# A zero row stored first, queries laid out twice, first tiles copied one at a time, and store rows set early

## The chip, the cores and the metric

The kernel runs on one core of a Trainium2 chip. The metric is the device time of one launch in microseconds (us). The trace comes from one profiled execution; its times count from the start of its span.

## What is computed

Four images of 16 x 16 places with 192 channels go through four residual blocks; each block normalises its input first. Blocks A, B and D are mixtures of experts, C is attention with relative positions.

```python
x = x + A(_ln_c(x))        # 8 experts, 2 chosen, width 512, plus a shared gated layer
t = t + B(_ln_t(t))        # 8 experts, 1 chosen, width 768
x = x + Cn(_ln_c(x))       # 12 heads of 16, over the 256 places of an image
t = t + D(_ln_t(t))        # 8 experts, 2 chosen, width 768

# in Cn:
rel_h = einsum('bhwc,hkc->bhwk', r_q, Rh)   # by the query's row
rel_w = einsum('bhwc,wkc->bhwk', r_q, Rw)   # by the query's column
attn = attn + rel_h[..., :, None] + rel_w[..., None, :]
out = softmax(attn) @ v
```

## The kernel before

The program is written out engine by engine: each of SyncE (SP), GpSimd (POOL), ScalarE (ACT), TensorE (PE) and VectorE (DVE) has a function with its instructions in order, and semaphores hold them together. So an engine runs exactly what stands there in that order, and an instruction that waits holds up all behind it on the same engine or queue.

**Stages A, B and D.** The 1024 tokens, 8 tiles of 128, are normalised into `xn`, which SP stores to `x_rows` in DRAM (`store_xn`). Row 0 of `x_rows` is a row of zeros, from which empty places of a tile are fetched; in the kernel before, SP stores it (semaphore `pad_row`, L352) behind all weights of stage A and ahead of `store_xn`. `route` on VectorE works out who goes to which expert; GpSimd's `place_tokens` (L492, L495) makes an operand of it, TensorE's `table` (L772) multiplies it out, and VectorE turns the result into the rows to fetch and to store and the experts of each tile. GpSimd waits for `pad_row` ahead of `place_tokens(A)`. In stage A, TensorE's `shared_up(5)` to `shared_up(7)` (L866, L868) and the shared output (L902) stand behind `table(A)`.

Then the tiles of 128 sorted tokens follow: 20 in A, 12 in B, 20 in D. Each half of a tile has its own expert. For tile j:

- GpSimd's `fetch(j)` copies the rows (L506) and issues an indirect DMA (L509); four tiles are in flight.
- TensorE transposes the tile (`tile_xt`, L783 to L786), VectorE copies it out (`take_channels`, L1260).
- VectorE copies the two experts' first layers into the tile's own buffers (`take_layer`, four copies at L1255). `first_layers` does this for tiles 0 and 1, one after the other, before anything else of the tiles.
- TensorE multiplies (`up`, L807), ScalarE applies gelu (L622), TensorE multiplies (`down`, L822 and L824), VectorE adds the bias into `y` (L1282).
- GpSimd's `store(j)` waits for `y`, copies the rows (L517), and issues an indirect DMA to `y_rows` (L519). Its rows stand between the fetches on GpSimd: `fetch(j + 4)`, `store(j)`.

When the last stores have landed, SP loads `y_rows` back (L371) and the next block's normalisation starts.

**Stage C.** TensorE makes the queries (`query_block`, L927) and VectorE copies them into `q_rel` (L1354). `rel_block(0, g)` multiplies them with the row positions and `rel_block(1, g)` with the column positions, 16 products of 128 columns each (L948). In `q_rel` a token's number is (image, y, x), x fastest, so the queries of one row lie side by side and those of one column 16 elements (64 bytes) apart. VectorE copies the row products out (L1360); of the column products, two groups go out on ScalarE (L684) and two on VectorE (L1365), both with 16 elements from one written element to the next. TensorE's other three `key_block`s and the first two `value_block`s follow. SP spills queries, both products and half of the keys to DRAM (L396), waits for all four spills, and loads them back in another layout (`augment`, L416 and L417). `scores` (L996) waits for that load.

`keep_warm` (L730) is a run of products of an identity matrix, whose results nobody reads.

Of the kernel before, what the change touches and what calls it, by code (L numbers as in the profile page):

```python
# [19 lines left out]
BATCH, SIDE, C = 4, 16, 192  # L20
TOKENS = BATCH * SIDE * SIDE
NT = TOKENS // P
CH = C // 2
# [7 lines left out]
HALF = TOKENS // 2  # L31
# [11 lines left out]
DEPTH = 4  # L43
# [6 lines left out]
def build(nc, a, out):  # L50
# [5 lines left out]
    with ExitStack() as ctx:  # L56
# [3 lines left out]
        def sem(name):  # L60
            return ctx.enter_context(nc.semaphore(name))
# [78 lines left out]
        def carve(words, rows, *dims):  # L140

            n = 1
            for d in dims:
                n *= d
            at = taken.get(words.tensor.name, 0)
            assert at + n <= words.shape[1], (words.tensor.name, at, n)
            taken[words.tensor.name] = at + n
            ap = words[0:rows, at:at + n]
            if len(dims) == 1:
                return ap  # L150
            names = "abcd"[:len(dims)]
            return ap.rearrange(f"p ({' '.join(names)}) -> p {' '.join(names)}", **dict(zip(names, dims)))
# [30 lines left out]

        q_rel = carve(w1_words, CH, 3, 2, TOKENS)
        k_all = carve(w1_words, CH, 2, TOKENS)
        xnt = carve(w2_words, CH + 1, 2, TOKENS)
        rel = [carve(w2_words, CH, SIDE, CH) for _ in "hw"]
        wqkv = carve(w2_words, CH + 1, 2, 3 * C)
# [77 lines left out]
        def moved(s, j):  # L266

            u = j % DEPTH
            earlier = {"A": (), "B": (A,), "D": (A, B)}[s.name]
            return 16 * (sum(in_buffer(e.tiles, u) for e in earlier) + j // DEPTH + 1)  # L270
# [20 lines left out]
            sem(f"attn_{n}") for n in (  # L291
                "xt_ps", "xt", "q_ps", "q", "k_ps", "k", "relh_ps", "relh", "relw_ps", "relw", "v_ps", "v", "spilled",
                "v_pad", "s_ps", "max", "max_ps", "less", "t_ps", "exp", "o_ps", "o", "sum_ps", "over", "wide", "over_ps", "norm", "out_ps", "added"))
        c_spilled_late = sem("attn_spilled_late")
        c_aug = [sem(f"attn_aug{r}") for r in range(RING)]
        stored_out = sem("stored_out")
        block = ctx.enter_context(nc.Block())
# [26 lines left out]
        def _(sp):  # L324
            def load_gate(s, name):
                w = a[name]
                rows = CH * 2
                sp.dma_start(s.gate[0:CH, :, :], w[0:rows, :].rearrange("(c p) e -> p c e", p=CH)).then_inc(s.gate_in, 16)
                if s.gate_rows > CH:
                    sp.dma_start(s.gate[CH:CH + 1, 1, :], w[rows:rows + 1, :]).then_inc(s.gate_in, 16)  # L330

            load_gate(A, "gate_a")
            for dst, w in ((sw1, "sw1"), (sw3, "sw3")):
                sp.dma_start(dst[0:CH, :, :], a[w][0:C, :].rearrange("(c p) f -> p c f", p=CH)).then_inc(shared_in, 16)
                sp.dma_start(dst[CH:CH + 1, 1, :], a[w][C:C + 1, :]).then_inc(shared_in, 16)
# [11 lines left out]
            load_experts(A, "fc1", "fc1_b", "fc2", "fc2_b")  # L347
            load_gate(B, "gate_b")
            load_gate(D, "gate_d")

            sp.wait_ge(zeros_ready, 1)
            sp.dma_start(x_rows[0:1, :], zeros[0:1, 0:C]).then_inc(pad_row, 16)  # L352

            def by_token(rows, k, g):

# [86 lines left out]
        def _(pool):  # L442
# [56 lines left out]
            def tiles(s):  # L499

                def fetch(j):
                    u, row_set = j % DEPTH, j + tiles_before[s.name] + 1
                    pool.wait_ge(s.row_of, 1)
                    if j >= DEPTH:
                        pool.wait_ge(s.tile_xt_ps, j - DEPTH + 1)
                    pool.tensor_copy(fetch_row[u][:, :], row_of[:, j:j + 1]).then_inc(fetch_row_set, 1)  # L506
                    pool.wait_ge(s.in_rows, 16 * GROUPS * s.choices)
                    pool.wait_ge(fetch_row_set, row_set)
                    pool.indirect_dma_start(  # L509
                        out=xs[u], out_offset=None, in_=x_rows,  # L510
                        in_offset=bass.IndirectOffsetOnAxis(fetch_row[u][:, :], 0)).then_inc(tile_x[u], 16)

                def store(j):
                    u, row_set = j % DEPTH, j + tiles_before[s.name] + 1
                    pool.wait_ge(s.row_of, 2)
                    pool.wait_ge(s.y, j + 1)
                    pool.tensor_copy(store_row[u][:, :], back_row_of[:, j:j + 1]).then_inc(store_row_set, 1)  # L517
                    pool.wait_ge(store_row_set, row_set)
                    pool.indirect_dma_start(  # L519
                        out=y_rows, out_offset=bass.IndirectOffsetOnAxis(store_row[u][:, :], 0),  # L520
                        in_=y[u], in_offset=None).then_inc(stored[u], 16)

                for j in range(DEPTH):
                    fetch(j)
                for j in range(s.tiles):
                    if j + DEPTH < s.tiles:
                        fetch(j + DEPTH)
                    store(j)
# [69 lines left out]
        def _(act):  # L598
# [74 lines left out]
            def key_block(i):  # L673
                n = QKV_ORDER[i]
                act.wait_ge(c_k_ps, i + 1)
                act.activation(k_all[:, n // 2, HALF * (n % 2):HALF * (n % 2) + HALF], k_banks[i][0:CH, :], ACT.Copy,
                               scale=HD ** -0.5).then_inc(c_k, 1)

            key_block(0)
            for g in range(2):  # L680
                act.wait_ge(c_relw_ps, g + 1)
# [36 lines left out]
        def _(pe):  # L718
# [223 lines left out]
                last.then_inc(c_v_ps, 1)  # L942

            def rel_block(i, g):
                by_place = q_rel[:, 0].rearrange("p h (b y x) -> p h b y x", b=BATCH, x=SIDE)
                for at in range(4 * g, 4 * g + 4):
                    src = by_place[:, :, :, at, :] if i == 0 else by_place[:, :, :, :, at]
                    last = pe.matmul((relh_banks, relw_banks)[i][g][0:CH, (at % 4) * P:(at % 4 + 1) * P], rel[i][:, at, :], src,  # L948
                                     start=True, stop=True)
                last.then_inc((c_relh_ps, c_relw_ps)[i], 1)  # L950
# [17 lines left out]

            pe.wait_ge(rel_ready, 2)
            pe.wait_ge(c_q, 4)  # L970
            for g in range(4):
                rel_block(0, g)
            for g in range(4):
# [140 lines left out]
        def _(dve):  # L1114
# [131 lines left out]
            def take_layer(s, j, u, first):  # L1246

                for half in range(2):
                    dve.reg_load(tile_expert[u][half], expert_of[0:1, ds(2 * j + half, 1)])
                if not first:  # L1250
                    dve.wait_ge(s.h_ps, 2 * j - 2)
                for half in range(2):
                    e = dve.snap(tile_expert[u][half], min_val=0, max_val=E - 1)
                    for c, rows in ((0, P), (1, REST + 1)):
                        dve.tensor_copy(s.tile_w[u][half][0:rows, c, :],  # L1255
                                        s.w_in[0:rows, c, ds(e, 1), :].rearrange("p o f -> p (o f)"))

            def take_channels(s, j, u):
                dve.wait_ge(s.tile_xt_ps, j + 1)
                dve.tensor_copy(xt[u], tile_x_ps[u]).then_inc(s.tile_xt, 1)  # L1260

            def first_layers(s):

                dve.wait_ge(s.expert_of, 1)
                dve.wait_ge(s.weights, 16 * WEIGHT_LOADS)
                for u in range(2):
                    take_layer(s, u, u, True)

            def experts(s):
                def step(j, u, first, left):  # L1270
                    for half in range(2):
                        dve.reg_mov(y_expert[half], tile_expert[u][half])
                    if left >= 2:
                        take_layer(s, j + 2, u, False)
                        take_channels(s, j + 2, u)
                    dve.wait_ge(s.y_ps, j + 1)
                    if j >= DEPTH:
                        dve.wait_ge(stored[j % DEPTH], moved(s, j - DEPTH))
                    for half in range(2):
                        rows = slice(half * SEG, (half + 1) * SEG)  # L1280
                        e = dve.snap(y_expert[half], min_val=0, max_val=E - 1)
                        last = dve.tensor_tensor(y[j % DEPTH][rows, :], y_banks[u][rows, 0:C],  # L1282
                                                 s.bias[rows, ds(e, 1), :].rearrange("p o c -> p (o c)"), ALU.add)
                    last.then_inc(s.y, 1)

                for u in range(2):
                    take_channels(s, u, u)
                step(0, 0, True, 2)
                step(1, 1, True, 2)
                for j in range(2, s.tiles - 3):  # L1290
                    step(j, j % 2, False, 2)
                for u in range(3):
                    step(s.tiles - 3 + u, (s.tiles - 3 + u) % 2, False, 2 - u)
# [195 lines left out]
```

## Time and profile before

| | |
|---|---|
| median of 3 runs (lowest to highest) | 536.48 us (533.63 to 541.35) |
| the profiled execution's own time | 538.85 us |
| its span | 537.1 us |
| mean granted TensorE clock, share of full | 0.96 |
| busy: TensorE, its weight load, VectorE, GpSimd, ScalarE | 483.4, 409.7, 291.2, 185.1, 165.8 us |
| HBM read and written | 42.66 and 12.98 MB |

The span's time less the busy time is what an engine waited or idled. A busy TensorE need not be a fast one: its granted clock has two levels, 1.2 and 2.4 GHz, shown as 0.50 and 1.00, and every product takes twice as long at the lower one. Line numbers in rows are those of the kernel before.

### The profile page before, as it was taken

The numbers are of one execution on the slowest core, as the hardware profiler recorded it, in microseconds if no ns is written. First come the engines' busy times: TensorE is split into PE (matmuls) and PEld (weight loads), VectorE is DVE, ScalarE is ACT, GpSimd is POOL, SyncE is SP. The second block draws the span as 40 slices with busy tenths as digits, with TensorE's granted clock in tenths as the row PEclk, the third lists the DMA queues.
The fourth block names the chain that finished last, engine by engine and source line by source line (L and its number), as shares of the span: only waits on it lengthen the run. The fifth ranks groups of instructions, "written<-read, shape, count | busy, mean of one in ns | idle before, by whom it ended". The sixth has DMA issues, their size and how long they took to land.

```text
span 537.1 us, 18294 instructions
## 1 busy us (share of the span) xinstructions
PE 483.4 (90%) x7560; PEld 409.7 (76%) x7560; DVE 291.2 (54%) x747; ACT 165.8 (31%) x284; POOL 185.1 (34%) x306
## 2 busy tenths in 40 slices
PE   6969998999998799998999999998795999999970
PEld 6535887988987799997685766665695999999960
DVE  5451366676476465652632656553458455656544
ACT  2303043443211144345112243333111343443410
POOL 5413046676312535532530001000205355545430
PEclk9988999999999799998998999998999899999995
DMA  8991057677151101112135399960020111111105
GB/s 257 277 270 29 1 169 219 203 209 206 41 148 56 38 18 47 42 25 78 40 118 167 97 230 237 242 150 0 29 90 16 32 40 40 41 45 43 34 29 177
DMA packets 48005, 56.81 MB, mean 106 GB/s; under 512 B 5293, under 2 KB 39727, under 8 KB 47922
## 3 DMA queue, kind: packets, MB, share of 16 engines
q1 hardware_dynamic: 41700, 44.54, 31.4%
q0 software_dynamic: 4992, 10.23, 6.7%
q8 instruction: 61, 1.00, 0.8%
q10 hardware_dynamic: 1232, 0.89, 0.6%
q14 instruction: 20, 0.16, 0.1%
HBM read 42.66 MB, written 12.98 MB: 104 GB/s over the span
## 4 chain that ended last, share of the span: by engine, by line
PE 68%; DVE 10%; DMA 8%; SPq 6%; issue 4%; POOL 3%; DVEq 0%; ACT 0%; POOLq 0%
PE bank L807 21%; PE bank L822 14%; PE bank L996 5%; DMA gather<-x_rows,fetch_row 4%; PE bank L1019 4%; PE bank L927 3%; SPq L343 2%; PE bank L1034 2%; PE bank L783 2%; PE bank L948 2%; PE bank L902 2%; PE bank L786 2%; PE bank L730 2%; PE bank L1057 2%; POOL y_rows L519 1%
## 5 line engine op out<-in xcount | busy, mean ns | idle before, releaser
L807 PEld LDWEIGHTS bank<-xt,arena 128*64 128x64 f32 (+1 forms) x3712 | 123.9, 141 | 4.4 <-DVE xt L1260 2.8
L807 PE MATMUL bank<-xt,arena 128*64 128x64 f32 (+1 forms) x3712 | 125.3, 224 | 2.2 <-DVE xt L1260 2.2
L622 ACT ACTIVATE hidt<-bank 128x384 f32<-128x384 f32 (+1 forms) x104 | 46.7, 449 | 138.8 <-PE bank L807 134.7
L1255 DVE COPY arena<-w 128x768 f32 (+1 forms) x128 | 64.3, 563 | 14.8 <-issue 8.4
L824 PE MATMUL bank<-arena,hidt 128*64 128x192 f32 x384 | 72.4, 326 | 0.0
L822 PE MATMUL bank<-w,hidt 128*64 x384 | 72.4, 326 | 0.0
L519 POOL DMA_INDIRECT y_rows<-gather,store_row x52 | 61.4, 1181 | 23.4 <-POOL store_row L517 21.7
L730 PE MATMUL bank<-ident 128*128 128x128 f32 x480 | 62.9, 289 | 6.5 <-POOL token_at L479 4.0
L509 POOL DMA_INDIRECT gather<-x_rows,fetch_row x52 | 54.1, 1040 | 39.8 <-POOL fetch_row L506 38.7
L730 PEld LDWEIGHTS bank<-ident 128*128 128x128 f32 x480 | 59.3, 202 | 7.1 <-POOL token_at L479 4.0
L1282 DVE TENSOR_TENSOR gather<-bank,w_bias 64x192 f32<-64x192 f32 x64 | 22.7, 355 | 58.3 <-PE bank L824 57.8
L822 PEld LDWEIGHTS bank<-w,hidt 128*64 128x64 f32 x384 | 47.8, 137 | 5.5
L633 ACT ACTIVATE arena<-w 128x1152 f32 x32 | 37.2, 1164 | 36.3 <-DVE expert_of L1226 20.1
L824 PEld LDWEIGHTS bank<-arena,hidt 128*64 128x64 f32 x384 | 47.8, 137 | 0.0
L694 ACT ACTIVATE arena<-bank 128x512 f32<-128x512 f32 x48 | 26.0, 595 | 42.3 <-PE bank L1019 42.3
L1379 DVE TENSOR_REDUCE arena<-bank 128x2 f32<-128x512 f32 x48 | 31.0, 687 | 11.7 <-PE bank L996 11.7
L517 POOL COPY store_row<-back_row_of 128x1 int32<-128x1 int32 x52 | 11.2, 215 | 72.5 <-DVE gather L1282 72.5
L824 PE MATMUL bank<-xn,hidt 128*64 128x192 f32 x160 | 32.4, 326 | 0.0
L822 PE MATMUL bank<-arena,hidt 128*64 x160 | 32.4, 326 | 0.0
L586 POOL COPY arena<-arena 128x256 f32<-128x256 f32 x12 | 4.8, 400 | 76.2 <-DVE arena L1390 76.2
L1260 DVE COPY xt<-bank 128x256 f32<-128x256 f32 x52 | 22.1, 425 | 16.0 <-PE bank L786 15.5
L783 PE MATMUL bank<-ident,gather 128*64 128x128 f32 x104 | 21.0, 284 | 9.3 <-DMA gather<-x_rows,fetch_row 8.8
(180 smaller groups left out, 801.1 us busy)
## 6 DMA issues: line engine op xcount, KB each, us to landing
w<-in_w_b SPq DMA_DIRECT2D x8, 576.0 KB
w<-in_w_d SPq DMA_DIRECT2D x8, 576.0 KB
x_rows<-xn SPq DMA_DIRECT2D x20, 192.0 KB, 2.6
arena<-in_fc SPq DMA_DIRECT2D x8, 384.0 KB
w<-in_w_b SPq DMA_DIRECT2D x8, 384.0 KB
w<-in_w_d SPq DMA_DIRECT2D x8, 384.0 KB
xn<-y_rows SPq DMA_DIRECT2D x12, 192.0 KB, 3.2
q_rows<-w SPq DMA_DIRECT2D x3, 768.0 KB, 4.3
```

What stands on the lines that cost most here:

```text
L509: pool.indirect_dma_start(out=xs[u], out_offset=None, in_=x_rows, in_offset=bass.IndirectOffsetOnAxis(fetch_row[u][:, :], 0)).then_inc(til ...
L519: pool.indirect_dma_start(out=y_rows, out_offset=bass.IndirectOffsetOnAxis(store_row[u][:, :], 0), in_=y[u], in_offset=None).then_inc(stor ...
L622: act.activation(hidt[u][:, n * per:(n + 1) * per, :], h_ps[u][n][:, 0:per * P].rearrange("p (k t) -> p k t", t=P), ACT.Gelu).then_inc(s.h ...
L633: act.activation(s.tile_out[j % 2], s.w_out[:, ds(e, 1), :, :].rearrange("p o k c -> p (o k) c"), ACT.Copy).then_inc(tile_out_in, 1)
L730: pe.matmul(scratch[:, 0:P], ident[:, :], ident[:, :], start=True, stop=True)
L783: pe.matmul(dst[0:SEG, 0, :], src[:, 0:SEG], ident[:, :], start=True, stop=True)
L807: last = pe.matmul(h_ps[u][n][g * SEG:(g + 1) * SEG, k * P + half * SEG:k * P + (half + 1) * SEG], s.tile_w[u][half][0:rows, c, f:f + SEG] ...
L822: pe.matmul(y_banks[u][0:SEG, 0:C], hidt[u][:, k, 0:SEG], s.w_out[:, ds(e, 1), k, :], start=(k == 0), stop=(k == s.chunks - 1))
L824: last = pe.matmul(y_banks[u][SEG:P, 0:C], hidt[u][:, k, SEG:P], s.tile_out[u][:, k, :], start=(k == 0), stop=(k == s.chunks - 1))
L996: last = pe.matmul(s_banks[(first + h) % 3][:, n * HW:(n + 1) * HW], q_ring[s % RING][rows, p, n * P:(n + 1) * P], k_ring[s % RING][rows, ...
L1255: dve.tensor_copy(s.tile_w[u][half][0:rows, c, :], s.w_in[0:rows, c, ds(e, 1), :].rearrange("p o f -> p (o f)"))
L1379: dve.tensor_reduce(neg_max[s % 2][:, i // 2, :, 64 * (i % 2) + 3 * HD], s_banks[h % 3].rearrange("p (n k) -> p n k", n=QT), AX.X, ALU.max ...
```

## The change

Four edits, which do not depend on each other.

1. SP stores the zero row right behind the first gate weights, ahead of all other weights.
2. ScalarE copies the queries out of their PSUM banks a second time, into `q_by_column`, where a token's number is (image, x, y). `rel_block(1, g)` reads that copy, in which the queries of one column lie side by side. TensorE waits for all four copies ahead of the first `rel_block`, since the row products go to the banks that the queries were in.
3. `first_layers` copies only tile 0's layers; tile 1's come after tile 0's `take_channels`.
4. GpSimd's `store(j)` copies the rows first and then waits for `y`. From tile 4 on it first waits for `stored[u]` of tile j - 4, whose DMA reads the same row buffer.

```diff
             load_gate(A, "gate_a")
+            sp.wait_ge(zeros_ready, 1)
+            sp.dma_start(x_rows[0:1, :], zeros[0:1, 0:C]).then_inc(pad_row, 16)
...
             load_gate(D, "gate_d")
-
-            sp.wait_ge(zeros_ready, 1)
-            sp.dma_start(x_rows[0:1, :], zeros[0:1, 0:C]).then_inc(pad_row, 16)
...
                     pool.wait_ge(s.row_of, 2)
-                    pool.wait_ge(s.y, j + 1)
+                    if j >= DEPTH:
+                        pool.wait_ge(stored[u], moved(s, j - DEPTH))
                     pool.tensor_copy(store_row[u][:, :], back_row_of[:, j:j + 1]).then_inc(store_row_set, 1)
                     pool.wait_ge(store_row_set, row_set)
+                    pool.wait_ge(s.y, j + 1)
                     pool.indirect_dma_start(
...
+            for i in range(4):
+                n = QKV_ORDER[i]
+                act.wait_ge(c_q, i + 1)
+                act.activation(q_by_column[:, n // 2, HALF * (n % 2):HALF * (n % 2) + HALF].rearrange("p (b x y) -> p b y x", x=SIDE, y=SIDE),
+                               q_banks[i][0:CH, :].rearrange("p (b y x) -> p b y x", x=SIDE, y=SIDE), ACT.Copy).then_inc(c_q_by_column, 1)
             key_block(0)
...
-                by_place = q_rel[:, 0].rearrange("p h (b y x) -> p h b y x", b=BATCH, x=SIDE)
+                by_place = (q_rel[:, 0], q_by_column)[i].rearrange("p h (b y x) -> p h b y x", b=BATCH, x=SIDE)
                 for at in range(4 * g, 4 * g + 4):
-                    src = by_place[:, :, :, at, :] if i == 0 else by_place[:, :, :, :, at]
+                    src = by_place[:, :, :, at, :]
...
             pe.wait_ge(c_q, 4)
+            pe.wait_ge(c_q_by_column, 4)
...
-                for u in range(2):
-                    take_layer(s, u, u, True)
+                take_layer(s, 0, 0, True)
...
-                for u in range(2):
-                    take_channels(s, u, u)
+                take_channels(s, 0, 0)
+                take_layer(s, 1, 1, True)
+                take_channels(s, 1, 1)
```

On SP's queue, the end of stage A's weights in the kernel before: the zero row (`gather` is the memory that holds the zeros) stands behind both later gates and just ahead of the stores of `xn`.

```order
L328 DMA gateb<-in_gate_b 96x2x8
L330 DMA gateb<-in_gate_b 1x8
L328 DMA gated<-in_gate_d 96x2x8
L330 DMA gated<-in_gate_d 1x8
L352 DMA x_rows<-gather 1x192
L363 DMA x_rows<-xn 128x2x192 x8
```

The start of the same queue in the changed kernel:

```order
L329 DMA gatea<-in_gate_a 96x2x8
L335 DMA x_rows<-gather 1x192
L337 DMA arena<-in_sw 96x2x512
L338 DMA arena<-in_sw 1x512
L337 DMA arena<-in_sw 96x2x512
L338 DMA arena<-in_sw 1x512
```

The zero row is the second DMA now, and what stood behind it (the stores of `xn`) follows the gates directly.

On VectorE, the start of stage D's tiles before, from the last copy of tile 0's layers on (`arena` holds the tiles' own layers, `w` all experts, `bank` the transposed tile):

```order
L1255 COPY arena<-w 65x768
L1249 TENSOR_LOAD expert_of x2
L1253 ISA
L1255 COPY arena<-w 128x768
L1255 ISA
L1255 COPY arena<-w 65x768
L1253 ISA
L1255 COPY arena<-w 128x768
L1255 ISA
L1255 COPY arena<-w 65x768
L1260 COPY xt<-bank 128x256 x2
```

The same place in the changed kernel:

```order
L1263 COPY arena<-w 65x768
L1268 COPY xt<-bank 128x256
L1257 TENSOR_LOAD expert_of x2
L1261 ISA
L1263 COPY arena<-w 128x768
L1263 ISA
L1263 COPY arena<-w 65x768
L1261 ISA
L1263 COPY arena<-w 128x768
L1263 ISA
L1263 COPY arena<-w 65x768
L1268 COPY xt<-bank 128x256
```

Tile 0's `xt` went ahead of tile 1's four layer copies; tile 1's stayed behind them.

On ScalarE, the start of stage C before (`arena,own_pair` are the positions, then the transposed tokens, a key block, column products and the other key blocks):

```order
L665 ACTIVATE w<-arena,own_pair 96x256 x12
L670 ACTIVATE w<-bank 96x2x128 x8
L676 ACTIVATE w<-bank 96x512
L684 ACTIVATE w<-bank 96x4x64 x4
L676 ACTIVATE w<-bank 96x512 x3
```

And in the changed kernel:

```order
L667 ACTIVATE w<-arena,own_pair 96x256 x12
L672 ACTIVATE w<-bank 96x2x128 x8
L684 ACTIVATE w<-bank 96x2x16x16 x4
L678 ACTIVATE w<-bank 96x512
L691 ACTIVATE w<-bank 96x4x64 x4
L678 ACTIVATE w<-bank 96x512 x3
```

The four copies of the queries came in between the tokens and the first key block.

## Rows read from the trace of the kernel before

**Rows 1.** The page's chain that ended last, by engine, shares of the span.
```profile
PE 68%; DVE 10%; DMA 8%; SPq 6%; issue 4%; POOL 3%; DVEq 0%; ACT 0%; POOLq 0%
```

**Rows 2.** Timeline of GpSimd, stage A: start, length, work, idle time before and releaser.
```profile
36.56 0.73 POOL L492 TENSOR_TENSOR tile_w<-tile_w,token_tile 128x320 bf16<-128x320 f32 x1 [14.81 <-DMA x_rows<-gather]
...
40.85 1.22 POOL L509 DMA_INDIRECT gather<-x_rows,fetch_row  x1 [1.16 <-DMA x_rows<-xn]
```

**Rows 3.** Timeline of VectorE, the last operand of the table in stage A.
```profile
31.24 1.22 DVE L1209 TENSOR_TENSOR hidt<-place_no,slot_place 128x1024 bf16<-128x1024 f32 x1
```

**Rows 4.** Timeline of TensorE, the table of stage A.
```profile
38.11 0.69 PE L772 MATMUL bank<-tile_w,hidt 128*128 128x40 bf16 x16 [4.13 <-POOL tile_w L495]
```

**Rows 5.** Chain of waits behind that table: start, length, what.
```profile
38.80 1.89 PE bank L866 x2
...
45.01 0.86 PE bank L866 x2
...
51.89 10.40 PE bank L902 x64
```

**Rows 6.** TensorE by window: length, busy (products), granted clock, DMA share, GB/s.
```profile
38.00:39.00 1.00, 0.89 (x17) 0.50 0.61 203
...
250.00:251.00 1.00, 1.00 (x7) 0.50 0.28 98
...
280.00:281.00 1.00, 1.00 (x7) 0.50 0.02 8
```

**Rows 7.** Chain of waits, start of stage C.
```profile
264.45 6.88 PE bank L927 x16
271.33 10.45 PE bank L948 x64
281.78 7.53 PE bank L927 x12
...
292.82 1.11 PE bank L996 x8
```

**Rows 8.** Timeline of VectorE, start of stage C: the last query copy, the last column product.
```profile
269.65 0.69 DVE L1354 COPY w<-bank 96x512 f32<-96x512 f32 x1 [1.03 <-PE bank L927]
...
281.82 1.01 DVE L1365 COPY w<-bank 96x256 f32<-96x256 f32 x2 [0.73 <-PE bank L948]
```

**Rows 9.** Timeline of ScalarE, the first column product.
```profile
276.60 1.02 ACT L684 ACTIVATE w<-bank 96x256 f32<-96x256 f32 x2 [4.64 <-PE bank L948]
```

**Rows 10.** Timeline of SP's queue: the spill of the keys, the first load back.
```profile
285.85 0.30 SPq L396 DMA_DIRECT2D k_rows<-w  x1
288.81 0.30 SPq L416 DMA_DIRECT2D arena<-q_rows  x1
```

**Rows 11.** Timeline of TensorE, the end of stage B.
```profile
249.02 9.85 PE L730 MATMUL bank<-ident 128*128 128x128 f32 x72 [2.48 <-DVE w L1349]
```

**Rows 12.** Timeline of VectorE, start of stage D's tiles.
```profile
410.65 4.03 DVE L1255 COPY arena<-w 128x768 f32 x8 [0.84 <-DVE expert_of L1226]
414.60 0.40 DVE L1260 COPY xt<-bank 128x256 f32<-128x256 f32 x1
```

**Rows 13.** Timeline of TensorE, start of stage D's tiles.
```profile
415.06 1.97 PE L807 MATMUL bank<-xt,arena 128*64 128x64 f32 x48 [1.62 <-DVE xt L1260]
```

**Rows 14.** Timeline of TensorE, start of stage B's tiles.
```profile
180.49 0.39 PE L783 MATMUL bank<-ident,gather 128*64 128x128 f32 x1 [2.79 <-DMA gather<-x_rows,fetch_row]
```

**Rows 15.** Timeline of GpSimd: the last store of stage D, the first of stage A.
```profile
521.17 0.18 POOL L517 COPY store_row<-back_row_of 128x1 int32<-128x1 int32 x1 [0.29 <-DVE gather L1282]
521.85 0.98 POOL L519 DMA_INDIRECT y_rows<-gather,store_row  x1 [0.49 <-POOL store_row L517]
...
72.97 1.50 POOL L519 DMA_INDIRECT y_rows<-gather,store_row  x1 [0.52 <-POOL store_row L517]
```

**Rows 16.** Timeline of VectorE, layer copies beside that first store.
```profile
72.48 1.43 DVE L1255 COPY arena<-arena 128x512 f32 x4 [0.36 <-PE bank L807]
```

**Rows 17.** Who waited for whom, tiles of stage A: total us, times, longest.
```profile
POOL store_row L517 <- DVE gather L1282: 12.8, 6, 5.7
```

More of the change, by code:

```diff
@@ L185, in build @@
         k_all = carve(w1_words, CH, 2, TOKENS)
+        q_by_column = carve(w1_words, CH, 2, TOKENS)
         xnt = carve(w2_words, CH + 1, 2, TOKENS)
@@ L293, in build @@
                 "v_pad", "s_ps", "max", "max_ps", "less", "t_ps", "exp", "o_ps", "o", "sum_ps", "over", "wide", "over_ps", "norm", "out_ps", "added"))
-        c_spilled_late = sem("attn_spilled_late")
+        c_spilled_late, c_q_by_column = sem("attn_spilled_late"), sem("attn_q_by_column")
         c_aug = [sem(f"attn_aug{r}") for r in range(RING)]
```

## The prediction

> **What bounds the kernel now.** I read the page's chain first: 68% of the span is TensorE, 10% VectorE, 8% DMA [rows 1]. So what TensorE does while it is the last to end counts, and so do the places where it waits; an edit on GpSimd or ScalarE is worth only what TensorE gets of it. The timelines of the four places that the edits touch come next, and the granted clock beside them, because a wait of TensorE is often paid twice: once as idle time, and once more at the lower clock that follows it. After the idle 4.13 ahead of stage A's table [rows 4] the clock is 1.2 GHz [rows 6], and the products behind take 1.89 where the same pair takes 0.86 later [rows 5]. After the idle 2.48 behind stage B's tiles [rows 11] it is 1.2 GHz too [rows 6]. And it falls once with no idle time at all: at 280, in the middle of the products with the column positions [rows 6, 7].
>
> **Zero row first.** GpSimd's first operand of the table stood idle for 14.81 until the zero row had landed, and started at 36.56 [rows 2]; TensorE's table waited 4.13 for it and started at 38.11 [rows 4], so TensorE had been free at 33.98. With the zero row second in SP's queue that wait goes. What is late next? The table's other operand is done on VectorE at 31.24 + 1.22 = 32.46 [rows 3]. GpSimd's two operations need about 1.5 (0.73 for one [rows 2]) and can start when their input is there, which is before that VectorE operation; even at twice their length they end ahead of 33.98. So TensorE goes on without a pause: 4.13. Then the clock: from 38.80 to 51.89 six shared products of two halves run, twelve pairs of 0.86 at 2.4 GHz, 10.3; they took 13.09 [rows 5]. Without the pause the clock stays up, another 2.8. **Together 6.9**, and it reaches the end, since TensorE is busy from there through the shared output, 51.89 to 62.29 [rows 5]. The first tiles' fetches don't come earlier: they wait for the stores of `xn` and start at 40.85 [rows 2]. The tiles are wanted after the shared output, then at 62.29 - 6.9 = 55.4 at the earliest, 14 behind that, so the cover holds. The new place costs one DMA issue, 0.3 as the key spill's [rows 10], ahead of weights that TensorE needs much later: nothing. Bounds: 4.1 (the clock falls anyway) to 7.2.
>
> **Queries by column.** The four copies of column products start 1.74 apart, from 276.60 on ScalarE to 281.82 on VectorE [rows 8, 9]: that is one group of four products. Four groups make 6.97 of L948's 10.45, so the row products, of the same size, take 3.48 [rows 7]. They differ in what they read: side by side, or every 16th element. Read side by side, the columns take 3.48 too: TensorE saves 3.5. The key blocks behind take 7.53 for three, the four blocks before 6.88, so 5.16 for three at 2.4 GHz: another 2.4 if the clock no longer falls, as it didn't in the row products [rows 6, 7]. TensorE is then 5.9 earlier.
>
> The price is four copies on ScalarE and TensorE's wait for them. ScalarE has nothing else there until the first key block. The last query block is copied by VectorE until 269.65 + 0.69 = 270.34 [rows 8]; then ScalarE's fourth copy runs. The nearest row is a write with the same 16-element step, two of 256 elements in 1.02 [rows 9]; so it ends by 271.4, and TensorE's products began at 271.33 [rows 7]: 0.1 late. Bounds 0 and 1.
>
> But `scores` doesn't wait for TensorE alone. The last column product is out at 281.82 + 1.01 = 282.83 [rows 8]; the spills of it and of the keys follow, the loads back start at 288.81 [rows 10], and the scores at 292.82 [rows 7]. In the changed kernel the first column group is ready at 271.4 + 3.48 + 0.87 = 275.8, ScalarE copies two groups until 277.8, VectorE the others from 277.5 until 279.5: 3.3 earlier. The keys come at 278.4 + 1.72 (a quarter of 6.88) and a copy of 0.6, 280.7, 5.1 earlier than 285.85 [rows 10], but their spill queues behind that of the column products. I take the 6.0 between the last copy and the loads back as unchanged, so the DMA chain gains 3.3 and becomes the bound; TensorE would stand ready 2.4 ahead of it. **3.3**; bounds 3.3 less a fall of the clock in that new pause (below), and 5.1 if the two spills overlap.
>
> **First tile's layers.** In stage D VectorE copies eight pieces in 4.03 and only then takes tile 0, at 414.60; TensorE waited 1.62 for that since its transposes [rows 12, 13]. With tile 1's half of the copies behind, layer 0 is done at 412.7, before the transposes end at 413.44 (415.06 - 1.62), so the wait is what the copy takes, 0.40 and some 0.1 around it: **1.1** saved. Layer 1 (2.0) then runs from 414 to 416.2, beside `up` of tile 0's first half, 1.97 [rows 13], and tile 1's transposes, so it is not missed. Bounds 0 and 2.1 (the pause being shorter, the clock may stay up; that is worth at most half of 1.97). In stage B it is worth nothing: TensorE waited 2.79 for the gather itself until 180.49 [rows 14], and eight copies would have been the wait only if they had been longer. In stage A layer copies take 1.43 [rows 16] and stand ready long before; layer 1 goes beside tile 0's `up` now: 0, at worst 0.5 late.
>
> **Store rows early.** At a stage's end the last store's row copy starts at 521.17 and its DMA at 521.85 [rows 15]. The copy and its semaphore now pass before `y` is there: 0.68 saved, 0.45 if the DMA's own preparation still follows the wait. The next block waits for that landing, so it counts in full in A, B and D: 3 x 0.6 = **1.8** (1.3 to 2.0). The new wait, for the store four tiles back, holds up the row copy, the store and the fetches queued behind them on GpSimd, and through those TensorE; it bites only if a store lands later than four tiles on, so I cost it at nothing.
>
> Within stage A it could count more, since a fetch queued behind a store may be late. GpSimd found `y` missing six times [rows 17]; six times 0.68 would be 4.1. I count nothing: the first such store took 1.50, from 72.97 to 74.47, and VectorE's four layer copies ran from 72.48 to 73.91 [rows 15, 16], where a store with no copies beside it took 0.98 [rows 15]. It looks as if the store cannot end until 0.56 behind the copies, whenever it starts. Issued at 72.3, it has the same copies beside it, and the fetch behind it starts at 74.5 as before.
>
> The Trainium skill, "SBUF — State Buffer", section "SBUF: two separate sides", says that while VectorE copies fp32 from SBUF to SBUF, GpSimd cannot write the descriptors of its DMAs; by that the store gives 0 within stage A, without it up to 4.1.
>
> **Sum.** 6.9 + 3.3 + 1.1 + 1.8 = 13.1. The profiled execution's own time is 538.85, 2.4 above the median of the runs, so 525.8 on its scale and 536.48 - 13.1 = **523.4** as a median.
>
> **Rivals.**
> *The clock falls in the new pause of stage C.* TensorE idles about 2.4 there, as much as the 2.48 after which the clock was low [rows 6, 11]. Then the first scores take twice their 1.11 [rows 7], and what follows is slower for some us; stage A's fall cost 2.8. I put it at 1.1 to 2.8 and the time at 525.5. For it: the length of the pause. Against: the same fall in stage D may go away, so the two nearly offset each other.
> *More comes back*: the early stores do help stage A's fetches (2 of the 4.1), the spills overlap (1.8), stage D's clock holds (1.0): 518.6. Against it stands the 1.50 of that store.
> *The zero row is not what the table waits for*, because GpSimd's operands come late for another reason. Then 6.9 is lost: 530.3. The row names the zero row as the releaser, and the sequence of SP explains it.
> *Slower: ScalarE's copies hold up TensorE.* All four must be done before the first row product. They run one after another from about 264.5 on, when the first query block is done [rows 7]; the 13.1 is gone when the last ends 13.1 behind 271.4, which needs (271.4 + 13.1 - 264.5) / 4 = 5.0 each, and at 7.7 each the kernel takes 547. The row of the same kind says 1.0 [rows 9].
>
> **How the numbers follow.** Forecast 523.4 with a chance of 0.50; clock in the pause 0.21; more comes back 0.20; zero row not the cause 0.06; slower 0.03. A change of 2%, 10.7 us, is about what a measurement of this kernel can tell from none. The forecast lies 2.4 beyond that, so most of its half is faster; of the clock case about a third. Faster 0.76, within 2% 0.21, slower 0.03. The range goes from all upper bounds (7.2 + 5.1 + 2.1 + 2.0 and part of 4.1, about 19) to the lower ones (the prologue's 3.3 less 2.8, D nothing, stores 1.3, about 8.5), 517.5 to 528.0, and one us more at each end for the scatter of the runs: 516.5 to 529.0.
>
> **What would show it.** The table of stage A starting at 34 with no idle ahead of it and granted clock 1.00 behind; L948's successor taking 7.0 for both kinds of products, key blocks 5.2; scores starting 3 to 4 earlier relative to those products, with TensorE idle before them and a DMA as the releaser; the idle ahead of stage D's first `up` at 0.5; y to store DMA about 0.15 to 0.35 at each stage's end; tile to tile times of stage A as before. Wrong would make it a fourth query copy that ends well after 271.4, or a table still waiting for GpSimd.

## The result, and the profile after

| | before | changed |
|---|---|---|
| median (lowest to highest), 14 runs each | 537.46 us (531.87 to 545.79) | 529.50 us (524.13 to 535.69) |
| ratio, 95% interval | | 0.9863 [0.9825, 0.9902] |
| span of the profiled execution | 537.1 us | 533.9 us |
| its own time | 538.85 us | 535.69 us |

The changed kernel is 8.0 us faster by the medians (9.2 by the means): a gain, but under 2%, and 5 us short of the 13.1 that was forecast. Medians here and below are over all runs; ratios leave out, for each kernel, the runs that are more than 1.5% above its fastest. The profiled execution of the changed kernel is 6.2 above its median. It has two stalls of TensorE in stage A, 1.34 and 3.25, with the clock low for some 7 behind the second; experiment 4 looks into those.

In the rows of the changed kernel `scores` is L1004, the table L779, `keep_warm` L737, the position products L955, `up` L814. The page's chain by engine, as in [rows 1]: the 6% of SP's queue (SPq) has gone to 0.

```profile
PE 71%; DVE 10%; DMA 10%; issue 4%; POOL 3%; ACT 1%; SPq 0%; DVEq 0%; POOLq 0%
```

Stage A, GpSimd's timeline: the table's first operand now waits for VectorE instead of the zero row and starts 8.5 earlier than in [rows 2]. The first fetch starts at 39.43, 1.4 earlier.

```profile
28.09 0.73 POOL L492 TENSOR_TENSOR tile_w<-tile_w,token_tile 128x320 bf16<-128x320 f32 x1 [5.59 <-DVE tile_w L1211]
...
39.43 1.22 POOL L509 DMA_INDIRECT gather<-x_rows,fetch_row  x1 [3.73 <-DMA x_rows<-xn]
```

The chain of waits there, for [rows 4, 5]: the table follows TensorE's other work with nothing between, the pairs behind it take 0.86 from the start, and the shared output begins at 44.92 instead of 51.89, 6.97 earlier.

```profile
34.11 0.40 PE bank L779 x16
...
35.46 0.86 PE bank L875 x2
...
44.92 10.40 PE bank L909 x64
```

Start of stage C, TensorE's timeline, for [rows 7]. The 64 position products take 7.20 (10.45 before), the three key blocks 5.32 (7.53). Then TensorE waits 1.92 for the loads of the keys.

```profile
264.61 7.04 PE L934 MATMUL bank<-w 96*96 96x512 f32 x16
271.87 7.20 PE L955 MATMUL bank<-w 96*96 96x128 f32 x64 [0.23 <-ACT w L684]
278.91 5.32 PE L934 MATMUL bank<-w 96*96 96x512 f32 x12
...
286.68 1.05 PE L737 MATMUL bank<-ident 128*128 128x128 f32 x8
289.66 1.67 PE L1004 MATMUL bank<-arena 48*128 48x256 f32 x8 [1.92 <-DMA arena<-k_rows]
292.12 2.08 PE L1004 MATMUL bank<-arena 48*128 48x256 f32 x8 [0.79 <-DVE arena L1387]
```

The price is in the second and third of these windows (busy shares of TensorE, its weight load, VectorE, ScalarE and GpSimd, then the granted clock, DMA share, GB/s): the clock is 1.2 GHz from about 290 to 300, and the scores take 1.67 and 2.08 instead of 1.11.

```profile
288.00:289.00 1.00, 0.00 (x0) 0.00 (x0) 0.00 (x0) 0.00 (x0) 0.00 (x0) 1.00 0.66 201
291.00:292.00 1.00, 0.33 (x2) 0.00 (x0) 0.63 (x2) 0.00 (x0) 0.00 (x0) 0.50 0.66 192
299.00:300.00 1.00, 1.00 (x5) 0.91 (x5) 0.00 (x0) 0.00 (x0) 0.00 (x0) 0.50 0.00 0
301.00:302.00 1.00, 1.00 (x12) 0.82 (x10) 1.00 (x3) 0.00 (x0) 0.00 (x0) 1.00 0.00 0
```

Stage D, TensorE's first `up`, for [rows 13]: 0.54 of idle time ahead of it instead of 1.62, and the 48 products take 1.62 instead of 1.97, with the clock at 2.4 GHz.

```profile
413.72 1.62 PE L814 MATMUL bank<-xt,arena 128*64 128x64 f32 x48 [0.54 <-DVE xt L1268]
```

The stores on GpSimd, for [rows 15]: the row copy of the last store of stage D is done early, but the DMA still starts 0.77 behind `y` (518.16); before it was 0.81 (`y` at 521.04). The first store of stage A begins 0.81 behind its `y` (65.16) and takes 1.55 beside the layer copies.

```profile
65.97 1.55 POOL L521 DMA_INDIRECT y_rows<-gather,store_row  x1 [5.96 <-DVE gather L1289]
...
517.97 0.19 POOL L518 COPY store_row<-back_row_of 128x1 int32<-128x1 int32 x1
518.93 0.98 POOL L521 DMA_INDIRECT y_rows<-gather,store_row  x1 [0.77 <-DVE gather L1289]
```

### The profile page after: what moved, and what is told of

Read it like the earlier page. It is cut to its first block, busy times and chain, and to the rows that moved or that the text cites. A ratio compares the mean times of both kernels' runs of the same rounds, so it can differ in the third digit from the quotient of the medians.

```text
span 533.9 us, 18338 instructions
## 1 busy us (share of the span) xinstructions
PE 479.9 (90%) x7560; PEld 409.4 (77%) x7560; DVE 290.7 (54%) x747; ACT 169.9 (32%) x288; POOL 186.8 (35%) x306
## 4 chain that ended last, share of the span: by engine, by line
PE 71%; DVE 10%; DMA 10%; issue 4%; POOL 3%; ACT 1%; SPq 0%; DVEq 0%; POOLq 0%
PE bank L814 21%; PE bank L829 14%; DMA gather<-x_rows,fetch_row 6%; PE bank L1004 5%; PE bank L1027 4%; PE bank L873 3%; PE bank L737 3%; PE bank L875 3%; PE bank L1042 2%; PE bank L790 2%; PE bank L909 2%; PE bank L793 2%; PE bank L934 2%; POOL y_rows L521 2%; PE bank L1065 2%
## 5 line engine op out<-in xcount | busy, mean ns | idle before, releaser
L814 PE MATMUL bank<-xt,arena 128*64 128x64 f32 (+1 forms) x3712 | 124.8, 224 | 4.3 <-issue 3.2
L814 PEld LDWEIGHTS bank<-xt,arena 128*64 128x64 f32 (+1 forms) x3712 | 123.2, 140 | 6.7 <-issue 3.4
L737 PE MATMUL bank<-ident 128*128 128x128 f32 x480 | 62.9, 289 | 6.5 <-POOL token_at L479 4.0
L737 PEld LDWEIGHTS bank<-ident 128*128 128x128 f32 x480 | 59.3, 202 | 7.1 <-POOL token_at L479 4.0
L831 PE MATMUL bank<-xn,hidt 128*64 128x192 f32 x160 | 33.7, 336 | 0.0
L829 PE MATMUL bank<-arena,hidt 128*64 x160 | 33.7, 336 | 0.0
L1004 PE MATMUL bank<-arena 48*128 48x256 f32 x192 | 28.7, 419 | 3.1 <-DMA arena<-k_rows 1.9
```

Source lines behind the costliest of these rows:

```text
L737: pe.matmul(scratch[:, 0:P], ident[:, :], ident[:, :], start=True, stop=True)
L814: last = pe.matmul(h_ps[u][n][g * SEG:(g + 1) * SEG, k * P + half * SEG:k * P + (half + 1) * SEG], s.tile_w[u][half][0:rows, c, f:f + SEG] ...
L829: pe.matmul(y_banks[u][0:SEG, 0:C], hidt[u][:, k, 0:SEG], s.w_out[:, ds(e, 1), k, :], start=(k == 0), stop=(k == s.chunks - 1))
L831: last = pe.matmul(y_banks[u][SEG:P, 0:C], hidt[u][:, k, SEG:P], s.tile_out[u][:, k, :], start=(k == 0), stop=(k == s.chunks - 1))
L1004: last = pe.matmul(s_banks[(first + h) % 3][:, n * HW:(n + 1) * HW], q_ring[s % RING][rows, p, n * P:(n + 1) * P], k_ring[s % RING][rows, ...
```

## Experiments

Single runs of one kernel scatter by 5 to 16 us, so a time alone decides little below some 3 us; stretches of the traces decide the rest. Fourteen executions of twelve kernels left a trace, counting before and changed. "With" and "without" below sort those fourteen by whether an edit is in them.

### 1. Each edit alone

Four kernels, each the kernel before with one edit; they share 23 runs of the kernel before, median 538.72.

Zero row:

```diff
             load_gate(A, "gate_a")
+            sp.wait_ge(zeros_ready, 1)
+            sp.dma_start(x_rows[0:1, :], zeros[0:1, 0:C]).then_inc(pad_row, 16)
```

> The kernel before with the zero row alone stored ahead of the weights. Theory (the zero row was the whole cause of TensorE's idle 4.13 us ahead of the first routing table and of the half clock behind it): first up product some 6.9 us earlier, time about 6.9 us below the kernel before, about 530. Rival (something else keeps the prologue of A, and the changed kernel's earlier start came from another edit): no difference.

Median 532.94, 5.8 lower; ratio 0.9886 [0.9829, 0.9943]. TensorE's timeline has the table at 33.84 with no idle time:

```profile
33.84 0.56 PE L771 MATMUL bank<-tile_w,hidt 128*128 128x40 bf16 x16
```

The first `up` of stage A comes at 64.14 to 65.48 in the four traces without the edit and at 57.24 to 58.13 in the ten with it: by the means 7.0. The theory holds.

Queries by column:

```diff
-                    src = by_place[:, :, :, at, :] if i == 0 else by_place[:, :, :, :, at]
+                    src = by_place[:, :, :, at, :]
...
+                act.activation(q_by_column[:, ...].rearrange("p (b x y) -> p b y x", ...), q_banks[i]..., ACT.Copy)
```

> The kernel before with the queries laid out by column alone. Theory formed from the changed kernel's trace (the first scores come 3.5 us earlier, but a pause of about 1.9 us opens in front of them, the granted clock falls to 0.50 for about 10 us and gives it back): time within 2 us of the kernel before, the scores' pause in the trace and their first products at half clock. Rival (the prediction's sum; the clock fall in the changed kernel came with its other edits): about 3.3 us faster.

Median 535.46, 3.3 lower, but of six runs between 529.15 and 545.16; ratio 0.9863 [0.9788, 0.9939]. The trace has the pause, and here the clock held through it (TensorE's timeline, then a window):

```profile
292.27 1.13 PE L1003 MATMUL bank<-arena 48*128 48x256 f32 x8 [1.74 <-DMA arena<-k_rows]
294.23 1.13 PE L1003 MATMUL bank<-arena 48*128 48x256 f32 x8 [0.82 <-DVE arena L1386]
```

```profile
296.00:297.00 1.00, 1.00 (x8) 1.00 (x7) 0.69 (x2) 0.00 (x0) 0.00 (x0) 1.00 0.58 145
```

So the fall doesn't follow in every execution. In the one traced here the theory missed; the time can't tell it from the rival.

First tile's layers:

```diff
-                for u in range(2):
-                    take_layer(s, u, u, True)
+                take_layer(s, 0, 0, True)
...
+                take_layer(s, 1, 1, True)
+                take_channels(s, 1, 1)
```

> The kernel before with the first tile's layers and tokens in front of the second's alone. Theory: worth something only in stage D, where TensorE's idle 1.62 us ahead of the first up product and the half clock behind it go: 1.1 to 2.6 us faster. Rival (the gain in D was an accident of when the clock fell): 1.1 us or less, and the up products of D still at 0.50.

Median 539.71 over twelve runs (531.19 to 544.35), 1.0 higher; ratio 0.9896 [0.9845, 0.9947]. The time tells nothing. The traces do: from the end of stage C's projection to stage D's first `up` there are 27.99 to 28.01 in the six without the edit and 26.76 to 26.91 in the eight with it, 1.1 less. The clock behind it is a second part: stage D from there to its last `y` takes 104.40 to 104.44 in all eight, and without the edit 104.40 three times and 105.98 three times (before, zero row alone, and one below), when the clock fell.

Store rows early:

```diff
                     pool.tensor_copy(store_row[u][:, :], back_row_of[:, j:j + 1]).then_inc(store_row_set, 1)
                     pool.wait_ge(store_row_set, row_set)
+                    pool.wait_ge(s.y, j + 1)
                     pool.indirect_dma_start(
```

> The kernel before with the store rows written early alone. Theory formed from the changed kernel's trace (GpSimd spends about 0.77 us between the last wait and the store's DMA, whether the copy of the row stands there or not): no difference, 0 to 0.3 us, and the last store of D still about 0.8 us behind the last y. Rival (the prediction's term): 1.8 us faster, the last store's DMA 0.2 to 0.3 us behind y.

Median 540.23 over twelve runs, 1.5 higher; ratio 1.0021 [0.9982, 1.0060]. GpSimd's timeline at the end of stage D, whose last `y` is done at 523.71:

```profile
523.52 0.19 POOL L518 COPY store_row<-back_row_of 128x1 int32<-128x1 int32 x1
524.48 0.98 POOL L521 DMA_INDIRECT y_rows<-gather,store_row  x1 [0.77 <-DVE gather L1284]
```

The copy is out of the way and the 0.77 remain. The edit brings nothing that these times show: 0.04 at the end of stage D.

At the end of stage A it had even less to win. There the last `y` is done at 143.94, and GpSimd is still busy with the store before. In the kernel before:

```profile
144.44 0.19 POOL L517 COPY store_row<-back_row_of 128x1 int32<-128x1 int32 x1
144.91 0.99 POOL L519 DMA_INDIRECT y_rows<-gather,store_row  x1 [0.28 <-POOL store_row L517]
```

The DMA starts 0.97 behind `y` before and 0.92 in the changed kernel (143.87, 144.79). At the end of stage B it is 0.81 and 0.76.

### 2. Whose are the 0.77?

```diff
                     pool.wait_ge(s.y, j + 1)
+                    pool.memset(y_seen[:, :], 0)
                     pool.indirect_dma_start(
```

> The changed kernel with one tiny memset on GpSimd that takes the wait for y in front of each store, so that the store's DMA itself waits for nothing. Theory (an indirect DMA that waits begins 0.77 us behind the last wait's end, one that finds its waits fulfilled 0.28 us behind the instruction before it): the last store begins 0.5 to 0.6 us behind the last y, 0.2 us per stage won, nothing that a time can show. Rival (the 0.77 us belong to the DMA wherever the wait stands): 0.77 us or more from y to the store. Also a further look at the pause ahead of the first scores.

One run, 532.13. GpSimd's timeline around the same store; the last `y` is done at 514.03:

```profile
514.15 0.10 POOL L522 MEMSET y_seen<- 128x1 int32 x1
514.82 0.98 POOL L523 DMA_INDIRECT y_rows<-gather,store_row  x1 [0.57 <-issue]
```

GpSimd sees `y` after 0.12. The DMA, which now waits for nothing, still starts 0.57 behind the memset and 0.79 behind `y`. The rival holds for the time: 0.76 to 0.81 pass from `y` to the store in all three arrangements, so copy and semaphore in [rows 15] only ran inside a time that stays. It comes with the wait, though, and not with every indirect store: the last store of stage A, whose `y` was there already, starts 0.28 behind its row copy. What GpSimd does in this time no row shows.

### 3. Filling the pause, and leaving the columns out

Three kernels with the same eleven runs of the kernel before, median 538.66: the changed kernel again, the same without the queries by column, and the same with the pause filled:

```diff
             value_block(1)
-            keep_warm(4, bank[1])
+            keep_warm(10, bank[1])
```

> The changed kernel again, for a second look at the pause ahead of the first scores and as the partner of the others of this call. Theory: 8 to 10 us faster than the kernel before; the pause is there again (1.7 to 2.0 us, released by the loads of key rows), with or without the clock fall behind it. Rival (what the first trace lost there was the pause itself): first scores at half clock again.

> The changed kernel with the column products reading the queries by row again, as before. Theory (the columns bring 3.3 us to the first scores and lose part of it in some executions): 0 to 3 us slower than the changed kernel beside it, no pause ahead of the first scores. Rival (the columns bring what the prediction says in every execution): 3.3 us slower. Rival (they bring nothing in all): equal.

> The changed kernel with ten warming products instead of four between the first value blocks and the first scores: at 0.26 us each they fill about 1.6 us of the 1.9 us pause that the changed kernel's trace has there. Theory (in some executions the granted clock falls in that pause and takes up to 4.5 us, in others it doesn't): clock 1.00 through the first scores, which begin no later, and a median 1.5 to 4 us below the changed kernel run beside it. Rival (the clock fall in the one trace was chance and not the pause's): no difference to the changed kernel, within 1 us.

| | median of six | ratio to before |
|---|---|---|
| changed kernel again | 529.50 | 0.9830 [0.9790, 0.9869] |
| without the columns | 529.80 | 0.9829 [0.9791, 0.9868] |
| pause filled | 526.34 | 0.9763 [0.9720, 0.9807] |

The columns as changed bring nothing that these times show. With the pause filled the kernel is 3.2 below the changed kernel and 3.5 below the one without the columns. TensorE's timelines say why. The changed kernel again, with the pause and the slow scores behind it:

```profile
285.96 2.01 PE L1004 MATMUL bank<-arena 48*128 48x256 f32 x8 [1.77 <-DMA arena<-k_rows]
288.76 2.08 PE L1004 MATMUL bank<-arena 48*128 48x256 f32 x8 [0.79 <-DVE arena L1387]
```

Without the columns: slow position products and key blocks, no pause, fast scores.

```profile
265.94 10.61 PE L949 MATMUL bank<-w 96*96 96x128 f32 x64
276.38 8.06 PE L928 MATMUL bank<-w 96*96 96x512 f32 x12
...
286.89 1.05 PE L731 MATMUL bank<-ident 128*128 128x128 f32 x8
287.88 1.13 PE L997 MATMUL bank<-arena 48*128 48x256 f32 x8
```

Pause filled: 0.39 of it is left, and the scores are fast.

```profile
280.89 2.39 PE L737 MATMUL bank<-ident 128*128 128x128 f32 x20
283.67 1.13 PE L1004 MATMUL bank<-arena 48*128 48x256 f32 x8 [0.39 <-DMA arena<-k_rows]
285.62 1.13 PE L1004 MATMUL bank<-arena 48*128 48x256 f32 x8 [0.82 <-DVE arena L1387]
```

Stage C of all fourteen traces in three stretches: from the first query block to the first scores, from there to the last scores, and on to the end of the projection.

| | to the scores | scores | to the end | mean of the sum |
|---|---|---|---|---|
| five without columns | 30.41 to 31.26 | 71.87 to 71.89 | 22.26 to 24.88 | 125.5 |
| three with columns and four warming products, clock fell | 27.06 to 27.22 | 76.31 to 77.31 | 20.83 to 20.84 | 124.6 |
| one such, clock held (columns alone) | 29.65 | 71.84 | 20.84 | 122.3 |
| five with columns and ten warming products | 27.02 to 27.29 | 71.84 to 72.17 | 20.84 to 22.41 | 121.0 |

(The 29.65 has its first query blocks at 1.2 GHz; the other two stretches are the ones to compare.) The scores come 3.6 earlier, and the fall in the pause takes 4.4 to 5.4 of the scores' stretch. In those three traces the last stretch kept its clock, which is worth some 1.6; it did so in two traces without the fall, too (20.84 in both), so that the fall gives this back is not shown. The clock held in all five traces with ten warming products. With four warming products the columns are worth 1.5 at the end of stage C (125.5 less 124.0, the mean of all four), with ten 4.5. So the theory holds: in three of four traces the fall in the pause costs more in the scores' stretch than the 3.6 that the columns bring, and filling the pause wins about 3 us.

### 4. Do layers and store rows stall stage A?

Between the first `up` of stage A and that of stage B the traces lay far apart: 116.97, 117.38 and 117.62 in before, zero row and columns, 118.69 to 124.31 in the seven others to that point. All those seven had stalls of TensorE in the middle of a series of products, with no releaser that the profile shows. Here is the changed kernel's longest, on TensorE's timeline, and a window behind it, at 1.2 GHz:

```profile
126.96 0.51 PE L814 MATMUL bank<-xt,arena 128*64 128x64 f32 x11
130.71 1.34 PE L814 MATMUL bank<-xt,arena 128*64 128x64 f32 x21 [3.25 <-issue]
```

```profile
134.00:135.00 1.00, 1.00 (x22) 1.00 (x20) 0.65 (x3) 0.32 (x1) 0.00 (x0) 0.50 0.00 0
```

Since exactly the kernels with layers or store rows had them, I took these two edits for the cause. Four kernels, all with zero row, columns and ten warming products, with and without each of the two; the short diffs are those of experiment 1.

> The kernel before with the zero row and the columns, and ten warming products ahead of the first scores; without the layers and the store rows. Theory (TensorE's stalls of 1 to 3 us in the middle of a product series of stage A, seen in all seven traces of kernels with the layers or the store rows and in none of the three without, come with those two edits): no such stall, first up product of A to that of B about 117.5 us, time equal to or below that of the kernel with both. Rival (the stalls are chance, an instruction packet that lands late behind weights): stalls here too. By the forecast's terms alone 1.1 us slower than with the layers.

> As the one without layers and store rows, with the layers added. Theory: a stall of 1 to 3 us in A, 119 to 122 us from the first up product of A to that of B, and 1.1 us won in D: 0 to 3 us slower than without. Rival (chance): 1.1 us faster than without.

> As the one without layers and store rows, with the store rows early added. Theory: a stall of 1 to 3 us in A and nothing won anywhere: 1 to 4 us slower than without. Rival (chance): equal.

> The changed kernel with ten warming products again (layers and store rows both in), as the partner of the other three. Theory: a stall of 1 to 3 us in A as in its first trace, clock 1.00 through the first scores, about 526. Rival (chance): equal to the one without both, less 1.1 us for D.

| | median | longest stall in A | first `up` of A to that of B |
|---|---|---|---|
| neither | 530.49 (12 runs) | 3.20 | 126.17 |
| layers | 527.74 (6) | 2.02 | 121.82 |
| store rows | 528.43 (6) | 2.56 | 121.62 |
| both | 526.28 (6) | none | 115.96 |

The kernel before has a median of 540.42 over 17 runs beside these. The theory fell: the kernel with neither edit has the long stall, on TensorE's timeline

```profile
133.47 1.34 PE L812 MATMUL bank<-xt,arena 128*64 128x64 f32 x21 [3.20 <-issue]
```

and the one with both has none. The kernel with both is, moreover, the one with the pause filled in experiment 3, whose trace had a stall of 1.65 and 119.67 in the last column: the same program, with and without. So the stalls, in ten of fourteen traces, belong to the execution; whether an edit makes them likelier, so few traces can't tell. I take them for a good part of the scatter from run to run. The ratios of these four to the kernel before (0.9914 [0.9850, 0.9979], 0.9838 [0.9690, 0.9986], 0.9890 [0.9780, 1.0001], 0.9884 [0.9786, 0.9981]) overlap, so the order of the medians settles nothing about the two edits.

The changed kernel with ten warming products, run twice, has medians of 526.34 and 526.28. The changed kernel, run twice as well and once beside the first of these, has 529.50 both times. So filling the pause is a further gain, and by the medians that kernel is 12 to 14 us faster than the one before; its ratios, 0.9763 and 0.9884, say 2.4% and 1.2%.

## Why the prediction was wrong

| term | forecast | in the traces |
|---|---|---|
| zero row | 6.9 | 7.0 |
| queries by column | 3.3 | 3.6 at the scores, about 1.5 at the end of stage C |
| first tile's layers | 1.1 | 1.1, and 1.6 more in some executions |
| store rows early | 1.8 | 0.04 to 0.05 per stage end, 0.1 |
| sum | 13.1 | 9.7 to 10.5 |

The last column compares means of traces with and without; the 10.5 puts half of the 1.6 in for the layers, since the fall was there in three of six traces without them and in none of eight with them. The 14 runs of each kernel differ by 9.2 in the mean and 8.0 in the median. What is left between these sums and the 8.0 and 9.2 is less than the longest stall of stage A, 3.25. The runs beside the changed kernel also put the kernel before at 537.46 instead of 536.48, which would have moved the forecast up by 1.0.

**Zero row: right**, pause and clock, 4.13 and 2.8, with GpSimd's operand released by VectorE as said. The fetch came 1.4 earlier, not unchanged, and was not needed.

**Queries by column: right up to the scores, wrong at the end.** The 64 products took 7.20 (forecast 6.97 plus a 0.1 wait), the key blocks 5.32 (5.16), the four ScalarE copies 1.03 to 1.05 each (1.02), the loads back remained the bound, the pause was 1.92 (2.4). The step that failed is the choice between the sum and its first rival. The sum counted 3.3 as if the clock held in the new pause, and gave the fall a chance of 0.21; it came in three of four traces. I priced it at 1.1 to 2.8, by stage A's fall. It took 4.4 to 5.4 from the scores' stretch, because not only the first scores but the value blocks and the scores behind them ran at 1.2 GHz, some 10 us of work that is TensorE's. At the end of stage C the columns are worth about 1.5, not 3.3. The argument against the rival, that a fall in stage D may go away, was sound as such but of a different stage: it is worth 1.6 in three of six traces and can't offset this.

What the prediction read out of [rows 8, 9] holds: the column products are slow by what they read, and the clock costs only the key blocks behind. The second and third of the four copies that take them out, on ScalarE and VectorE, and a window of TensorE (length, busy, clock, DMA share, GB/s) in the second group:

```profile
278.34 1.02 ACT L684 ACTIVATE w<-bank 96x256 f32<-96x256 f32 x2 [0.72 <-PE bank L948]
280.08 1.01 DVE L1365 COPY w<-bank 96x256 f32<-96x256 f32 x2 [4.47 <-PE bank L948]
```

```profile
277.00:278.00 1.00, 1.00 (x6) 1.00 1.03 258
```

The second group took 1.74 (276.60 to 278.34) at 2.4 GHz and the fourth 1.74 (280.08 to 281.82) at 1.2 GHz. The window is at full clock; the fourth group's is in [rows 6]. So these products are an exception to what is said above of the lower clock, that every product takes twice as long there.

**Layers: right.** 1.1 in stage D. In stage B the first `up` has 0.53 idle ahead of it as before, and in stage A 0.60: nothing, as forecast.

**Store rows early: wrong.** I read the row copy and the 0.49 behind it as work in front of the DMA that would pass early. But 0.76 to 0.81 pass between a `y` that GpSimd waits for and the store, with the copy in that time or without it, so 0.04 to 0.05 came out per stage end where 0.6 was forecast. The lower bound, 0.45, still assumed that only a part stays. And at the end of stage A the last store doesn't wait for its `y`, so the term could not count in full there. The Trainium skill's rule that I weighed there ("SBUF — State Buffer", section "SBUF: two separate sides") was not put to the test, since no store of stage A starts earlier; its store beside VectorE's copies takes 1.55, one without 0.98, which agrees with it.

The range failed with these two: at 528.0 its lower bounds took 1.3 for the stores, and the one us for the scatter was less than its runs show. Nor does that end follow from the bounds of the terms. The 3.3 that it calls the prologue's is stage C's, and the zero row went in with its full 6.9. With each term's own lower bound it is 4.1 + 0.5 + 0 + 1.3 = 5.9 instead of 8.5, and the range would have reached 530.6, or 531.6 with the scatter.

## What to carry to other kernels

When an edit speeds TensorE up in front of a wait that doesn't move, price the new pause at once: by the work behind it at half the clock, not by the pause; and fill it with products nobody reads, if that is cheap. A time between a copy and a DMA is not the copy's to save unless a row shows the DMA starting earlier, behind a wait, without the copy. Before a small difference is put down to an edit, look for stalls that belong to the execution: here they sum to as much as 4.6 us in one trace, with a low clock behind them.

## What the runs showed of the hardware

- The granted clock fell while TensorE was busy without a gap, in the column products read 64 bytes apart, in all five traces that have them [rows 6], for 6 to 7 us. In the nine traces that read them side by side it never fell there. The products read 64 bytes apart were slow already before the fall and no slower in it, 1.74 a group at either clock where the row products took 0.87 at 2.4 GHz.
- Behind a pause of 1.77 to 1.92 us ahead of the scores the clock fell in three traces; behind one of 1.74 it held in a fourth. What tells these apart stays open.
- An indirect store of GpSimd that had to wait for `y` starts 0.76 to 0.81 us behind it at the ends of stages B and D, also where a memset takes the wait and the DMA itself waits for nothing (0.12, 0.10 and 0.57). One whose `y` was there starts 0.28 behind its row copy.
- TensorE stalls of up to 3.25 us in the middle of a product series, in ten of fourteen traces, at about the same products of stage A. I suspect its instructions: the profile lists an instruction queue with 61 packets, 1.00 MB in all. In the changed kernel's trace two of its packets lie 9.5 us apart around the stall (118.5 and 128.0), while expert weights are loaded (DMA share 0.92 to 1.09 from 125 to 128), and TensorE goes on 2.2 to 2.7 behind the second one; in the kernel before, where nothing stalls, three lie 4.5 to 6 apart there (124.0, 130.0, 134.5). All ten traces with a stall look like this: ahead of the longest one a packet comes 7.0 to 9.5 behind the one before it, and TensorE goes on 1.9 to 3.1 behind that packet. In the four without, the packets of this stretch are 4.5 to 7.0 apart. That the late packet is the cause was not tried.
